# A graph network's first layer: three buffers of counts, two steps of counts in a row, and one bank for each kind of small result

## Chip, cores and metric

The kernel runs on one core of one Trainium2 chip. The metric is device time in microseconds (us), the median of the runs. An engine is named here by its role: TensorE (PE, and PEld for its weight loads), VectorE (DVE), ScalarE (ACT), GpSimd (POOL) and SyncE (SP).

## What is computed

A residual block on a graph of 6,250 nodes with 206,250 edges, sorted by target: `x + GNN(relu(layernorm(x)))`. The network has three layers of this form; layer 0 is 128 wide in and 256 out.

```python
def _mean_agg(x, src, dst, n):
    msg_sum = jax.ops.segment_sum(x[src], dst, num_segments=n)
    cnt = jax.ops.segment_sum(jnp.ones((src.shape[0], 1), x.dtype), dst, num_segments=n)
    return msg_sum / jnp.maximum(cnt, 1.0)

def _sage_conv(x, src, dst, Wl, bl, Wr):
    agg = _mean_agg(x, src, dst, x.shape[0])
    out = agg @ Wl.T + bl + x @ Wr.T
    return out
...
h = _sage_conv(x, src, dst, Wl0, bl0, Wr0)
h = jax.nn.relu(_batch_norm(h, gamma0, beta0))
...
return jax.nn.log_softmax(h, axis=-1)
```

## The kernel before

Layer 0 turns the edge list into a matrix of edge counts, and uses it at once. The 6,250 targets are cut into 25 blocks of 250 (`NB`, `BD`); a block's counts are a matrix of 6,250 sources by 250 targets, kept as 49 tiles of 128 sources (`NA`). Everything is timed by steps: block c has 13 steps (`NST`), and step `t = 13 c + i` makes the counts of ten pairs of targets. One pass over the steps is written for each engine, and each engine runs its own list in order; semaphores tie them.

- **hots** (VectorE, `dve_hot`, L879): one-hot rows of the edges of two steps, from the table `tab`. Four buffers.
- **cells** (TensorE, `pe_cells`, L1178): 20 small matmuls on 64 rows each, in pairs on the two halves of the array, count the edges of a step into PSUM. `cells` has two buffers of two banks; step t waits until the counts of step t - 2 have been read (`a_cells`).
- **cast** (ScalarE, L654): copies the counts of the step to the ring `blk` in SBUF.
- **sums** (TensorE, `pe_agg`, L1186): while block c is counted, the 98 matmuls (49 tiles, a high and a low part of the features) on all 128 rows sum block c - 1. Seven or eight of them follow the cells of each step. Blocks take turns on banks 2 and 3.
- **mean** (VectorE, `dve_mean`, L888) scales the finished sums of block c - 2 in step 4 of block c. **Product** (TensorE, `pe_linear0`, L1192 and L1194, each matmul in two passes): block c - 2, step 5, into bank 7. ScalarE reads it in step 7 (L698), and `dve_stats` (L974) takes statistics.
- **h0** (TensorE L1305, ScalarE L704): in step 10 of blocks 1 to 13, transposes of the input rows, also through bank 7.

The edges of a block are found ahead of time, in batches of four blocks, by `chores`, a table from step to task. For the batch that follows the one starting at step t0: samples, rows and windows, `firsts` at t0 + 31 (TensorE moves the first positions by one row, L1164), `ends` at t0 + 34 (VectorE, L761), then GpSimd's gathers, `shift` at t0 + 38 to 41 (L770), `place` (GpSimd), `table` at t0 + 47 (L796 to L800), and a `turn` for each block at t0 + 48 to 51: TensorE transposes the table of the block (L1155, L1156) into bank 4, and ScalarE copies it to `tab` (L618). The first hot of a block waits for its `tab`. The sums of weights (`pe_sizes`, `pe_inverse`) share bank 4 late in the layer.

Layers 1 and 2 reload the count blocks from DRAM and sum again.

## Time and profile before

| | us |
|---|---|
| median of 3 runs (lowest, highest) | 1469.84 (1466.01, 1471.47) |
| profiled execution | 1472.57 |
| its span, first to last instruction | 1470.8 |
| TensorE busy in it | 1364.2 |
| granted TensorE clock, mean | 0.988 |

A row of the profile has the time for which an engine worked on an instruction. TensorE's rows overlap: a matmul's row includes the time that its data need to pass through, and the next one starts long before it ends. How densely TensorE works is seen from the starts. The clock is given as a share of 2.4 GHz; 0.50 is 1.2 GHz. Blocks are named below by the block that is counted: block 12 begins at 296.6 us.

### The profile page before, as it was taken

Reading aid. Unit: us, or ns where it says so; the run is one execution under the profiler, and the core shown is the slowest. Engines: PE = TensorE matmul, PEld = TensorE weight load, DVE = VectorE, ACT = ScalarE, POOL = GpSimd, SP = SyncE. Lnnn points to the kernel's source line nnn. Section 1 sums busy time; section 2 is a strip of 40 time slices with the busy share of each in tenths; the row PEclk is TensorE's granted clock in tenths of the full one; section 3 lists DMA queues with packets and bytes.
Section 4 is the critical chain, followed back from the end, with each engine's and each line's share of the span. In section 5 each row is a group of like instructions: output and inputs, shape, how many; then the busy total and the mean of one; then the engine's idle time right before and its main releaser. Section 6 shows DMA issues by size and latency. Waiting matters only on the chain.

```text
span 1470.8 us, 31363 instructions
## 1 busy us (share of the span) xinstructions
PE 1364.2 (93%) x13653; PEld 836.6 (57%) x13653; DVE 581.4 (40%) x1081; ACT 518.2 (35%) x848; POOL 552.8 (38%) x562
## 2 busy tenths in 40 slices
PE   1398999999999999999999999999999999899997
PEld 0276777777777778664444444444447754444445
DVE  5976776777777972211111111102011211222223
ACT  4895878787776783440000000000000520000001
POOL 3422131303122110004666666665661026566650
PEclk9998999999999999999999999999999999999999
DMA  5234544545443542347666666665652688889983
GB/s 162 97 148 152 193 171 152 173 180 204 171 172 141 190 180 97 97 158 239 225 221 203 238 203 216 232 230 187 217 180 80 198 300 299 279 291 326 317 300 97
DMA packets 91989, 291.15 MB, mean 198 GB/s; under 512 B 17538, under 2 KB 53012, under 8 KB 88612
## 3 DMA queue, kind: packets, MB, share of 16 engines
q1 hardware_dynamic: 63596, 228.73, 43.8%
q0 software_dynamic: 21824, 55.44, 12.0%
q10 hardware_dynamic: 6424, 4.88, 1.1%
q8 instruction: 111, 1.82, 0.5%
q14 instruction: 34, 0.28, 0.1%
HBM read 197.78 MB, written 91.22 MB: 196 GB/s over the span
## 4 chain that ended last, share of the span: by engine, by line
PE 69%; POOL 9%; ACT 6%; issue 6%; DMA 5%; DVE 3%; another core or an unknown queue 2%; ACTq 0%; DVEq 0%; SPq 0%; POOLq 0%
PE bank L1609 21%; PE bank L1186 16%; POOL hots L518 9%; PE cells L1609 9%; PE cells L1178 8%; DMA hots<-table,src_i 4%; ACT ring L654 4%; PE bank L1862 2%; PE cells L1675 2%; PE cells L1219 2%; PE bank L1612 2%; PE bank L1192 1%; PE bank L1194 1%; PE cells L1687 1%
## 5 line engine op out<-in xcount | busy, mean ns | idle before, releaser
L518 POOL DMA_INDIRECT hots<-table,src_i x444 | 420.7, 948 | 464.9 <-DMA table<-parts 218.7
L1609 PE MATMUL bank<-ring,parts 128*128 128x500 f16 x2058 | 461.8, 374 | 0.0
L654 ACT CAST ring<-cells 128x980 f16<-128x980 f32 (+1 forms) x325 | 335.5, 1059 | 122.1 <-PE cells L1178 104.7
L1186 PE MATMUL bank<-ring,parts 128*128 128x250 f16 (+1 forms) x2450 | 325.6, 275 | 3.7 <-issue 1.7
L1609 PEld LDWEIGHTS bank<-ring,parts 128*128 128x128 f16 x2058 | 192.4, 96 | 225.0 <-issue 11.5
L879 DVE TENSOR_TENSOR hots<-iotas,tab 128x980 f16<-128x980 f16 (+3 forms) x262 | 248.4, 1000 | 48.6 <-ACT tab L618 25.3
L1186 PEld LDWEIGHTS bank<-ring,parts 128*128 128x128 f16 (+1 forms) x2450 | 218.0, 99 | 40.0 <-issue 3.8
L1609 PE MATMUL cells<-ring,parts 128*128 128x500 f16 (+1 forms) x980 | 215.9, 373 | 0.0
L725 ACT ACTIVATE agmg<-cells,isp 128x124 f32<-128x124 f32 x20 | 7.3, 364 | 475.5 <-PE cells L1228 249.0
L1609 PEld LDWEIGHTS cells<-ring,parts 128*128 128x128 f16 (+1 forms) x980 | 90.8, 96 | 112.9 <-issue 9.4
L1178 PE MATMUL cells<-hots 64*128 64x49 f16 x4670 | 110.2, 187 | 42.2 <-DVE hots L879 29.0
L1178 PEld LDWEIGHTS cells<-hots 64*128 64x128 f16 x4670 | 82.6, 96 | 97.6 <-issue 59.5
L470 POOL DMA_INDIRECT rows_i<-in_dst_rows_dram,row_i x25 | 35.0, 1399 | 180.7 <-DVE row_i L744 174.9
L1755 DVE SCALAR_TENSOR_TENSOR Z<-bank,vec,agm 128x250 f32<-128x250 f32 x40 | 17.3, 474 | 214.8 <-PE bank L1862 147.8
L1938 ACT ACTIVATE junk<-rows_i 128x128 f32<-128x128 f32 (+1 forms) x49 | 14.7, 300 | 232.0 <-DVE rows_i L1988 137.6
L879 DVE TENSOR_TENSOR parts<-iotas,tab 128x2560 f16<-128x2560 f16 (+1 forms) x88 | 83.1, 987 | 16.1 <-remote 9.3
L481 POOL DMA_INDIRECT parts<-in_pairs_dram,first_i x25 | 28.4, 1134 | 84.9 <-DVE first_i L751 79.4
L1639 ACT ACTIVATE Z<-Z,bnw 128x256 f32<-128x256 f32 (+2 forms) x76 | 45.9, 655 | 1.6 <-DVE bnw L1628 1.6
L1862 PE MATMUL bank<-Z,wr 128*128 128x250 f32 x200 | 46.0, 374 | 0.0
L1178 PE MATMUL cells<-parts 64*128 64x49 f16 x1580 | 37.2, 187 | 9.2 <-DVE parts L879 5.7
L1661 DVE TENSOR_TENSOR parts<-cells,parts 128x512 f16<-128x512 f32 (+2 forms) x26 | 17.3, 666 | 69.2 <-ACT parts L1655 69.2
L1178 PEld LDWEIGHTS cells<-parts 64*128 64x128 f16 x1580 | 27.7, 96 | 27.3 <-issue 18.7
(211 smaller groups left out, 979.9 us busy)
## 6 DMA issues: line engine op xcount, KB each, us to landing
ring<-c_blocks SPq DMA_DIRECT2D x120, 750.0 KB
c_blocks<-ring SPq DMA_DIRECT2D x25, 3062.5 KB
ring<-c_blocks SPq DMA_DIRECT2D x40, 812.5 KB
rcb<-rc_row SPq DMA_DIRECT2D x69, 125.0 KB
hots<-table,src_i POOLq DMA_INDIRECT x444
Z<-in_x_dram SPq DMA_DIRECT2D x4, 768.0 KB, 7.2
table<-parts SPq DMA_DIRECT2D x2, 1536.0 KB
table<-parts ACTq DMA_DIRECT2D x2, 1536.0 KB
```

Source lines behind the costliest of these rows:

```text
L470: pool.indirect_dma_start(out=rows_i[:, k, :], out_offset=None, in_=dst_rows, in_offset=bass.IndirectOffsetOnAxis(ap=row_i[:, c:c + 1], ax ...
L518: pool.indirect_dma_start(out=got[layer][:, 5 * (r % NGOT) + i, :], out_offset=None, in_=tables[layer], in_offset=bass.IndirectOffsetOnAxi ...
L654: act.copy(blk[c % 2][:, :, :].rearrange("p a (d g) -> p a d g", d=GD)[:, :, :, GPS * i:GPS * i + n], cells[t % 2][:, :, 0:n * NA].rearran ...
L879: ins = dve.tensor_tensor(o[:, 0:q, :, :], iota2[:, 0:w, :].unsqueeze(1).to_broadcast((P, q, w, 2)), place.unsqueeze(2).to_broadcast((P, q ...
L1178: ins = pe.matmul(cells[t % 2][:, h, NA * g:NA * g + NA], bs[HE * h:HE * h + HE, q0 + g // 2, :, g % 2], ps[HE * h:HE * h + HE, q0 + g // ...
L1186: return pe.matmul(bank[b][:, 0:BD], view[0:r, a, part, m * P:m * P + P], blk[s][0:r, a, :], start=(a, part) == (0, 0), stop=(a, part) == ...
L1219: ins = pe.matmul(b[32 * j:32 * j + 32, 0:rowf[layer]], g[:, 2 * tile + j // 2, :, j % 2], got[layer][:, 5 * (r % NGOT) + i, :], start=(ti ...
L1609: ins = pe.matmul(bank[b][:, 0:2 * BD].rearrange("p (s d) -> p s d", s=2), lhs, ring[0:r, :, BD * a:BD * a + BD], start=(a, part) == (0, 0 ...
L1612: ins = pe.matmul(bank[b][:, 0:BD], lhs, blk[slot_of[layer][orders[layer][js[0]]]][0:r, a, :], start=(a, part) == (0, 0), stop=(a, part) = ...
L1639: act.activation(Z[:, k, c0:c0 + w], Z[:, k, c0:c0 + w], ACT.Relu, bias=bnw[:, layer, 5, k:k + 1], scale=bnw[:, layer, 4, k:k + 1]).then_i ...
L1675: ins = pe.matmul(bank[t % 3][0:r, 256 * (a - 2 * t):256 * (a - 2 * t) + 256], Z[:, k, P * a:P * a + r], wl[1][:, k, :], start=(k == 0), s ...
L1862: ins = pe.matmul(bank[lin_bank1(b)][:, BD * m:BD * m + BD], wr[1][:, k, m * P:m * P + P], Z[:, k, BD * b:BD * b + BD], start=(k == 0), st ...
```

## The change

- `cells` has three buffers, and a step waits for the one three steps back. With them six banks are taken.
- All sums go to bank 6 (`AGG0`), in odd steps and the last: 15 after the cells of two steps, 8 after step 12.
- Products, turned tables, moved firsts, h0 and the sums of weights all go to bank 7 (`MISC0`). Before each, TensorE waits until all that the bank held has been read (`pe_bank_read`).
- The product of block b moves to step 0 of block b + 3, and ScalarE reads it in the same step. The mean moves from step 4 to step 2, the statistics to step 8, h0 from step 10 to step 6, and the fourth turn of a batch from step 12 to step 2 of the next block. The sums of weights move to steps 4 and 1.

```diff
+NCELL = 3
...
-                chores[t0 + 48 + k] = ("turn", q + 1, c)
+                chores[t0 + (48, 49, 50, 54)[k]] = ("turn", q + 1, c)
...
+    made0 = {(b + 3, 0): b for b in range(NB - 2)}
+    made0[NB, 5] = NB - 2
+    firsts_steps = [t for t, (what, _, _) in chores.items() if what == "firsts"]
+
+    def made_before(t):
+
+        return sum(NST * c + i < t for c, i in made0)
+
+    def turned_before(t):
+
+        return 1 + sum(k < t for k in turn_step.values())
+
+    def moved_before(t):
+
+        return 1 + sum(k < t for k in firsts_steps)
+
+    def h0_before(t):
+
+        return sum(NST * c + 6 < t for c in range(1, NG + 1))
...
-        cells = [ctx.enter_context(nc.psum_tensor(f"cells{k}", [P, 2, 512], F32)) for k in range(2)]
-        bank = [cells[0][:, 0, :], cells[0][:, 1, :]] + \
-            [ctx.enter_context(nc.psum_tensor(f"bank{i}", [P, 512], F32))[:, :] for i in (2, 3, 4)] + \
-            [cells[1][:, 0, :], cells[1][:, 1, :], ctx.enter_context(nc.psum_tensor("bank7", [P, 512], F32))[:, :]]
+        cells = [ctx.enter_context(nc.psum_tensor(f"cells{k}", [P, 2, 512], F32)) for k in range(NCELL)]
+        bank = [cells[k][:, j, :] for k in range(NCELL) for j in range(2)] + \
+            [ctx.enter_context(nc.psum_tensor(f"bank{i}", [P, 512], F32))[:, :] for i in (6, 7)]
...
-        def agg_bank0(c):
-            return (2, 3)[c % 2]
+        AGG0, MISC0 = 6, 7
...
-                                 cells[t % 2][:, :, 0:n * NA].rearrange("p d (g a) -> p a d g", g=n)).then_inc(a_cells, 1)
+                                 cells[t % NCELL][:, :, 0:n * NA].rearrange("p d (g a) -> p a d g", g=n)).then_inc(a_cells, 1)
+                    b = made0.get((c, i))
+                    if b is not None:
+                        act.wait_ge(t_lin, b + 1)
+                        if b == 0:
+                            act.wait_ge(p_lo, len(act_groups))
+                            act.wait_ge(v_lo, len(vec_groups))
+                        for m in range(2):
+                            act.activation(Z[:, m, BD * b:BD * b + BD], bank[MISC0][:, BD * m:BD * m + BD], ACT.Identity,
+                                           bias=bias[0][:, m:m + 1]).then_inc(a_z, 1)
...
+                    if c >= 2 and i == 2:
+                        dve_mean(c - 2, [AGG0], 1.0 / S0, c - 1)
...
-                    if c >= 2 and i == 4:
-                        dve_mean(c - 2, [agg_bank0(c - 2)], 1.0 / S0, c - 1)
-                    if c >= 3 and i == 1:
-                        dve_stats(0, c - 3)
-                    elif c == NB and i == 11:
-                        dve_stats(0, c - 2)
+                    b = made0.get((c, i - (8 if c < NB else 4)))
+                    if b is not None:
+                        dve_stats(0, b)
...
+        def pe_bank_read(t):
+
+
+            pe.wait_ge(a_tab, turned_before(t))
+            pe.wait_ge(v_last, moved_before(t))
+            if made_before(t):
+                pe.wait_ge(a_z, 2 * made_before(t))
+            if h0_before(t):
+                pe.wait_ge(a_h0, h0_before(t))
...
-            pe.wait_ge(v_last, ends_before(c))
-            if c >= 1:
-                pe.wait_ge(a_tab, c)
-            pe.transpose(bank[4][:, 0:P], wrk[:, 1, k, :], ident)
-            pe.transpose(bank[4][:, P:2 * P], wrk[:, 2, k, :], ident).then_inc(t_turn, 1)
-
-        def pe_ends(q, tabs):
+            if c:
+                pe_bank_read(turn_step[c])
+            else:
+                pe.wait_ge(v_last, 1)
...
-            if t >= 2:
-                pe.wait_ge(a_cells, t - 1)
+            if t >= NCELL:
+                pe.wait_ge(a_cells, t - NCELL + 1)
...
+                    b = made0.get((c, i))
+                    if b is not None:
+                        pe.wait_ge(v_mean, b + 1)
+                        pe_bank_read(t)
+                        pe.wait_ge(v_wr0, 1)
+
+                        if c >= NB - 2:
+                            pe.wait_ge(v_sums, min(c - NB + 3, 2))
+                        if c == NB:
+                            pe.wait_ge(v_isp, 2 if i == 0 else 3)
+                        pe_linear0(b)
...
-                        if i == 0:
+                        if i == 1:
                             pe.wait_ge(a_cells, NST * c)
-                            if c >= 3:
-                                pe.wait_ge(v_mean, c - 2)
-                        upto = len(work) * (i + 1) // NST
+                            if c >= 2:
+                                pe.wait_ge(v_mean, c - 1)
+
+                        upto = len(work) * (i + 1) // NST if i % 2 or i == NST - 1 else done
                         for a, part in work[done:upto]:
                             if c == 1:
                                 parts_here(pe, group_of[a])
-                            ins = pe_agg((c - 1) % 2, small, 0, a, part, agg_bank0(c - 1))
+                            ins = pe_agg((c - 1) % 2, small, 0, a, part, AGG0)
...
-                    if c >= 2 and i == 5:
-                        b = c - 2
-                        pe.wait_ge(v_mean, b + 1)
-                        pe.wait_ge(a_h0, min(c - 1, NG))
-                        pe.wait_ge(v_wr0, 1)
-                        if b:
-                            pe.wait_ge(a_z, 2 * b)
-                        pe_linear0(b)
-                    if 1 <= c <= NG and i == 10:
+                    if 1 <= c <= NG and i == 6:
```

TensorE's list where block 11 passes into block 12, before. Cells are the counts, bank 2 and 3 the sums of blocks 10 and 11.

```order
L1178 MATMUL cells1<-hots 128x49 x10
L1186 MATMUL bank2<-ring,parts 128x250 x8
L1178 MATMUL cells0<-parts 128x49 x20
L1186 MATMUL bank3<-ring,parts 128x250 x7
L1178 MATMUL cells1<-parts 128x49 x20
L1186 MATMUL bank3<-ring,parts 128x250 x8
L1178 MATMUL cells0<-hots 128x49 x20
L1186 MATMUL bank3<-ring,parts 128x250 x7
L1178 MATMUL cells1<-hots 128x49 x20
L1186 MATMUL bank3<-ring,parts 128x250 x8
L1178 MATMUL cells0<-hots 128x49 x20
L1186 MATMUL bank3<-ring,parts 128x250 x7
```

The same place after; `bank6` has the sums, `bank7` the product.

```order
L1205 MATMUL cells2<-hots 128x49 x10
L1213 MATMUL bank6<-ring,parts 128x250 x8
L1205 MATMUL cells0<-parts 128x49 x20
L1219 MATMUL bank7<-Z,wr0 128x250
L1221 MATMUL bank7<-agm,wl0 128x250
L1219 MATMUL bank7<-Z,wr0 128x250
L1221 MATMUL bank7<-agm,wl0 128x250
L1205 MATMUL cells1<-parts 128x49 x20
L1213 MATMUL bank6<-ring,parts 128x250 x15
L1205 MATMUL cells2<-hots 128x49 x20
L1205 MATMUL cells0<-hots 128x49 x20
L1213 MATMUL bank6<-ring,parts 128x250 x15
```

The sums of two steps now stand together, and the product of block 9 stands between the cells of steps 0 and 1.

TensorE's list around the turns of block 12 (steps 9, 10 and 11), before. `bank4<-cf,parts` is a turn, `bank7<-cf,Z` h0.

```order
L1178 MATMUL cells1<-parts 128x49 x20
L1155 MATMUL bank4<-cf,parts 128x128
L1156 MATMUL bank4<-cf,parts 128x128
L1186 MATMUL bank3<-ring,parts 128x250 x8
L1178 MATMUL cells0<-hots 128x49 x20
L1155 MATMUL bank4<-cf,parts 128x128
L1156 MATMUL bank4<-cf,parts 128x128
L1186 MATMUL bank3<-ring,parts 128x250 x7
L1305 MATMUL bank7<-cf,Z 128x128 x4
L1178 MATMUL cells1<-hots 128x49 x20
L1155 MATMUL bank4<-cf,parts 128x128
L1156 MATMUL bank4<-cf,parts 128x128
```

The same turns after.

```order
L1205 MATMUL cells0<-parts 128x49 x20
L1182 MATMUL bank7<-cf,parts 128x128
L1183 MATMUL bank7<-cf,parts 128x128
L1213 MATMUL bank6<-ring,parts 128x250 x15
L1205 MATMUL cells1<-hots 128x49 x20
L1182 MATMUL bank7<-cf,parts 128x128
L1183 MATMUL bank7<-cf,parts 128x128
L1205 MATMUL cells2<-hots 128x49 x20
L1182 MATMUL bank7<-cf,parts 128x128
L1183 MATMUL bank7<-cf,parts 128x128
L1213 MATMUL bank6<-ring,parts 128x250 x15
```

Between the second and the third turn there is one run of cells, where there were cells and sums.

VectorE's list over step 12 of block 10 and the first steps of block 11, before. `agm` is the mean, `st` the statistics, `off` to `firsts` the windows of the next batch.

```order
L974 BN_STATS st<-Z 128x6 x2
L879 TENSOR_TENSOR hots<-iotas,tab 128x2560
L879 TENSOR_TENSOR hots<-iotas,tab 128x980
L879 TENSOR_TENSOR hots<-iotas,tab 128x2560
L879 TENSOR_TENSOR hots<-iotas,tab 128x980
L749 TENSOR_SCALAR off<-s 128x4
L751 SCALAR_TENSOR_TENSOR first_i<-row_i,off 128x4
L753 SCALAR_TENSOR_TENSOR firsts<-row_i,off 128x4
L888 SCALAR_TENSOR_TENSOR agm<-bank,rcb 128x250
L879 TENSOR_TENSOR parts<-iotas,tab 128x2560
```

And after.

```order
L900 TENSOR_TENSOR hots<-iotas,tab 128x2560
L900 TENSOR_TENSOR hots<-iotas,tab 128x980
L900 TENSOR_TENSOR hots<-iotas,tab 128x2560
L900 TENSOR_TENSOR hots<-iotas,tab 128x980
L909 SCALAR_TENSOR_TENSOR agm<-bank,rcb 128x250
L900 TENSOR_TENSOR hots<-iotas,tab 128x2560
L900 TENSOR_TENSOR hots<-iotas,tab 128x980
L770 TENSOR_SCALAR off<-s 128x4
L772 SCALAR_TENSOR_TENSOR first_i<-row_i,off 128x4
L774 SCALAR_TENSOR_TENSOR firsts<-row_i,off 128x4
L900 TENSOR_TENSOR parts<-iotas,tab 128x2560
```

The mean stands one hot earlier, ahead of the window's instructions, and the statistics are no longer between the first hots.

## Rows read from the trace of the kernel before

**Rows 1.** The page of the kernel before: span, and busy time by engine.

```profile
span 1470.8 us, 31363 instructions
PE 1364.2 (93%) x13653; PEld 836.6 (57%) x13653; DVE 581.4 (40%) x1081; ACT 518.2 (35%) x848; POOL 552.8 (38%) x562
```

**Rows 2.** Busy time by stretch: start:end, length, engines, clock, DMA share, GB/s.

```profile
0.00:65.83 65.83, 10.25 (x280) 8.16 (x281) 47.87 (x138) 37.62 (x69) 25.15 (x34) 1.00 0.40 113
65.83:539.07 473.24, 452.60 (x8294) 344.43 (x8293) 358.68 (x538) 367.91 (x482) 105.81 (x83) 0.97 0.46 171
575.00:1470.80 895.80, 865.60 (x4600) 454.35 (x4599) 161.90 (x373) 96.71 (x279) 420.72 (x444) 0.99 0.65 219
```

**Rows 3.** Timeline, block 12: start, length, engine, line, operation, idle time before.

```profile
300.40 0.44 PE L1178 MATMUL cells<-hots 64*128 64x49 f16 x20
300.77 1.03 PE L1186 MATMUL bank<-ring,parts 128*128 128x250 f16 x8
301.74 0.44 PE L1178 MATMUL cells<-hots 64*128 64x49 f16 x20
302.12 0.93 PE L1186 MATMUL bank<-ring,parts 128*128 128x250 f16 x7
302.97 0.33 PEld L1178 LDWEIGHTS cells<-hots 64*128 64x128 f16 x20 [0.21 <-issue]
302.97 0.44 PE L1178 MATMUL cells<-hots 64*128 64x49 f16 x20
```

**Rows 4.** TensorE's cells as a group (60 to 600 us), then early runs and a product.

```profile
L1178 PE MATMUL cells<-hots 64*128 64x49 f16 x4500 | 105.4, 186 | 18.2 <-ACT ring L654 7.1 <-DVE hots L879 6.4 <-issue 3.6
...
22.64 1.01 PE L1178 MATMUL cells<-parts 64*128 64x49 f16 x40 [2.57 <-DVE parts L879]
26.94 0.60 PE L1178 MATMUL cells<-hots 64*128 64x49 f16 x20 [3.28 <-DVE hots L879]
...
305.07 0.58 PE L1192 MATMUL bank<-Z,wr 128*128 128x250 f32 x2
305.49 0.58 PE L1194 MATMUL bank<-agm,wl 128*128 128x250 f32 x2
```

**Rows 5.** Busy time in blocks 1, 9, 20 and 23 (columns as in rows 2).

```profile
65.83:86.56 20.73, 18.67 (x357) 14.09 (x356) 20.56 (x29) 19.81 (x32) 5.23 (x3) 1.00 0.29 104
234.79:254.23 19.44, 18.86 (x367) 14.58 (x361) 13.10 (x22) 17.86 (x24) 1.14 (x2) 1.00 0.43 158
461.12:480.64 19.52, 19.47 (x370) 15.09 (x364) 18.35 (x36) 15.18 (x19) 1.34 (x1) 1.00 0.42 170
519.03:539.07 20.04, 18.73 (x364) 14.40 (x359) 16.43 (x25) 18.83 (x22) 2.85 (x2) 1.00 0.43 165
```

**Rows 6.** Waits of TensorE, 60 to 575 us: total us, times, longest.

```profile
PE cells L1178 <- ACT ring L654: 7.7, 22, 0.7
```

**Rows 7.** Timeline of the turns in block 12: ScalarE's copy and cast, TensorE's wait.

```profile
311.30 0.41 ACT L618 CAST tab<-bank 128x256 f16<-128x256 f32 x1
311.91 1.09 ACT L654 CAST ring<-cells 128x980 f16<-128x980 f32 x1 [0.20 <-PE cells L1178]
...
315.45 0.30 PE L1155 MATMUL bank<-cf,parts 128*128 128x128 f32 x1 [0.16 <-ACT tab L618]
```

**Rows 8.** Timeline of TensorE and VectorE in blocks 11 and 12.

```profile
273.94 0.41 DVE L888 SCALAR_TENSOR_TENSOR agm<-bank,rcb 128x250 f32<-128x250 f32 x1
...
280.85 0.38 PE L1164 MATMUL bank<-firsts,cf 128*127 128x4 f32 x2
...
281.27 0.16 DVE L761 TENSOR_SCALAR last_i<-bank 127x4 uint32<-127x4 f32 x1 [2.74 <-PE bank L1164]
...
286.28 0.29 DVE L770 TENSOR_SCALAR parts<-parts,cf 128x128 f32<-128x128 int32 x1 [2.14 <-issue]
...
302.47 0.69 DVE L800 SCALAR_TENSOR_TENSOR parts<-parts 128x512 f32<-128x512 int32 x1
...
310.17 0.33 PE L1155 MATMUL bank<-cf,parts 128*128 128x128 f32 x1
```

**Rows 9.** TensorE's stall in block 11, and the stretch at half clock behind it.

```profile
287.53 0.21 PE L1178 MATMUL cells<-hots 64*128 64x49 f16 x2 [0.51 <-issue]
288.25 0.35 PE L1178 MATMUL cells<-hots 64*128 64x49 f16 x13 [0.52 <-issue]
...
289.70:293.11 3.41, 3.41 (x52) 2.36 (x53) 3.41 (x8) 2.92 (x5) 0.00 (x0) 0.50 0.00 0
```

More of the change, by code:

```diff
@@ L617, in act_turn @@
                 act.wait_ge(v_hot, NHB * (c - NTAB + 1))
-            act.copy(tab[:, c % NTAB, :, :].rearrange("p v g -> p (v g)"), bank[4][:, 0:2 * P]).then_inc(a_tab, 1)
+            act.copy(tab[:, c % NTAB, :, :].rearrange("p v g -> p (v g)"), bank[MISC0][:, 0:2 * P]).then_inc(a_tab, 1)
         def relus_upto(g):
@@ L953, in dve_spread @@
             dve.wait_ge(t_sums, layer)
-            dve.tensor_scalar(sums.bitcast(F32), bank[4][:, 0:F], 2.0 ** 15 * 1.01, 1e-30,
+            dve.tensor_scalar(sums.bitcast(F32), bank[MISC0][:, 0:F], 2.0 ** 15 * 1.01, 1e-30,
                               ALU.mult, ALU.max).then_inc(v_own, 1)
@@ L1235, in pe_sizes @@
             for k in range(2):
-                ins = pe.matmul(bank[4][:, 0:F], ones[:, :], spread_words(layer, k).bitcast(F32), start=(k == 0), stop=(k == 1))
+                ins = pe.matmul(bank[MISC0][:, 0:F], ones[:, :], spread_words(layer, k).bitcast(F32), start=(k == 0), stop=(k == 1))
             ins.then_inc(t_sums, 1)
@@ L1254, in pe_last_linear @@
             pe.wait_ge(p_tot, 1)
-            pe.matmul(bank[6][:, 0:2], ones[0:GPB, :], tot[0:GPB, NB:NB + 2], start=True, stop=False)
-            pe.matmul(bank[6][:, 0:2], ones[:, :], gt[:, 0:2], start=False, stop=True).then_inc(t_tot, 1)
+            pe.matmul(bank[5][:, 0:2], ones[0:GPB, :], tot[0:GPB, NB:NB + 2], start=True, stop=False)
+            pe.matmul(bank[5][:, 0:2], ones[:, :], gt[:, 0:2], start=False, stop=True).then_inc(t_tot, 1)
             pe.wait_ge(v_mean, NB)
```

74 lines of the change are left out of this document (33 added, 41 removed).

## Prediction

> **What bounds the kernel now.** I read the split of the span first. Layer 0's steady part, from 65.83 us to 539.07 us, is 473.2 us of the 1470.8 us span; TensorE is busy 452.6 us of it, VectorE 358.7 and ScalarE 367.9 [rows 1, 2]. The reader should see that TensorE is the long pole there, and that both other engines are within a quarter of it. The 65.8 us ahead of it hold only 10 us of matmuls, and the 895.8 us of layers 1 and 2 run code that the change leaves alone, apart from the names of banks. So everything is decided between 65.8 and about 575 us.
>
> "Busy" hides something, since a matmul's row includes its latency. So I read the matmuls in order of time [rows 3]. Runs of sums start at 300.77, cells at 301.74, sums at 302.12, cells at 302.97 us. A step with eight sums lasts 1.34 us (300.40 to 301.74) and one with seven 1.23 us; a sum therefore costs 0.107 us, and what is left of the step is 1.23 - 7 x 0.107 = 0.48 us. Twenty cell matmuls span 0.44 us to the end of the last, and one lasts 0.186 us [rows 3, 4], so the last starts 0.26 us behind the first, and twenty cost 0.27 us. The other 0.21 us is neither sums nor cells: it is the two changes, from matmuls on all 128 rows to pairs on 64 and back. The weight loads show one side of it, 0.21 us of idle time ahead of the cells, waiting for nothing that the profile names [rows 3].
>
> The Trainium skill (TensorE: Matmul & The Clock Gate, "Wait — 56ns, not 53.3ns?") says that matmuls never start closer together than about 25 ns. By that figure twenty cells would take 0.50 us, my estimate from the page, the changes of kind nothing, and a merge would save nothing. The row decides otherwise: 0.26 us for nineteen starts is 14 ns each, since two halves of the array work side by side.
>
> **What the change saves.** Before, each of 13 steps in a block has one run of cells and one of sums. After, the sums of two steps follow two runs of cells. I counted the runs in the two instruction orders: 314 runs of cells become 220. From the fourth block of counts on (block 3, 22 blocks), a block has 8 runs in place of 13, plus one wherever something shares the step between two cells: the transposes of h (11 blocks), the turn at step 10 (5), the turn at step 2 (5), the weight sums (3). The product also parts the cells of steps 0 and 1, which is in the 8. 22 x 5 - 24 = 86; block 2 gives 5, block 1 gives 3. In block 1 VectorE is busy 20.56 us of 20.73 [rows 5], so these three save nothing. 91 x 0.20 = 18.2 us, if the second run of cells is as fast as the first. Forty in a row are in the trace only early: 1.01 us, where twenty take 0.60 [rows 4]. Less one latency of about 0.2 us that is 21 ns per start in both, so a longer run is not slower for its length. Were 21 ns the price of the second run at the full clock too, it would cost 0.41 us, not 0.27, and a merge would save 0.06: 5.5 us in all. That is the lower bound; I take 0.20.
>
> **What it adds on TensorE's path.**
> - Three turns, at steps 9, 10 and 11, now share one bank with the products. From one turn to the next there are two runs of cells or less. Turn 11 comes right behind turn 10 and one run of cells: from turn 10's start 0.25 us, 0.20, 0.27 and 0.1, so 0.8 us. ScalarE must in that time finish the cast of step 10, which it starts some 0.25 us behind its cells, and only then copy the table: 1.0 us of cast and 0.4 of copy [rows 7], which ends 1.6 us after turn 10's start. TensorE waits 0.8 us. Before, a run of seven or eight sums stood between the turns and the wait shown was 0.16 us [rows 7]. Five batches: +4.0 us. Bounds: nothing, if ScalarE is ahead, to 1.5 us each, if the cast of step 9 is late too.
> - The table must be ready for turn 9. In the third batch, from "firsts" on TensorE at 280.85 us to the turn at 310.17 us is 29.3 us; VectorE, with the gathers it waits for, needs from 281.27 to 303.16 us, 21.9 us. So it was done 7.0 us early [rows 8]. After, TensorE's stretch loses one product (4 x 0.42 = 1.7 us, [rows 4]; two lie in it now, one then), about seven switches (1.4), the half-clock stretch (1.7 of its 3.4) and the stall inside the cells (1.4), if these do not come back [rows 8, 9]: 23.1 us. VectorE's chain drops one pair of statistics (0.7 us), but its "firsts" come one mean and one hot later, so the gathers for the window heads end about 1.3 us later and push the tails' gathers: 22.5 us. The margin of 7.0 us shrinks to 0.6. A chain that is 1 us late in some batches: 5 x 0.5 = +2.5 us. What is queued behind a late turn is all of TensorE's block.
> - Blocks that are nearly full on another engine. VectorE has 18.35 us of work in the block from 461 us, ScalarE 18.83 in that from 519 us [rows 5]. TensorE's block would shrink from 19.5 to 18.6 us, so these and their neighbour give back about 2 us.
> - Products, moved from step 5 of the next block to step 0 of the one after, cost the same 1.7 us. They now stand between the last sum of a block and the first of the next. That covers the mean, which with one bank of sums must be made before the next block's sums begin: 0.41 us of VectorE [rows 8] against cells 0.37, product 1.7 and cells 0.3. VectorE asks for it right behind one hot of 2.0 us, which it will mostly have finished. I cost the single bank at nothing; without the product as cover it would be about 0.5 us x 23 = 11 us.
> - ScalarE waits in step 0 for that product, some 0.7 us. It casts at about 1.0 us a step against a pair of 2.33 us, and the third buffer carries it. The block with samples holds 17.86 us of its work [rows 5], under 18.4. The waits of the cells for it, 7.7 us in 22 waits [rows 6], should shrink by some 2 us, since the product's gap lets it catch up.
>
> Sum: -18.2 + 4.0 + 2.5 + 2 - 2 = -11.7 us. The profiled execution took 1472.57 us, 1.8 more than its span, and would become 1460.9. The median of the runs is 1469.84, 2.7 us lower; from it the change gives 1458 us. What a measurement can tell from no change is about 0.5%, 7.3 us: below 1462.5 is faster, above 1477.2 slower.
>
> **The rivals.**
> 1. All of the saving is kept: ScalarE runs ahead at the turns, VectorE's chain is in time. The waits of both vanish: 1469.8 - 18.2 - 2 = 1450 us. For it: VectorE is 7.0 us early now. Against it: the turns' own arithmetic. 0.15.
> 2. The gain is taken back. Either the second run of cells costs 0.41 us (5.5 us saved, 6.5 added: 1471), or the clock takes it. The granted clock was 0.50 for 3.41 us at 289.70, just behind a stall of 1.7 us inside a run of cells [rows 9]; half of the stretch, 1.7 us, is lost. One more such stretch in each batch is 5 x 1.7 = 8.5 us: 1467. For it: the turns' wait of 0.8 us is new in each. Against it: 0.8 us is half of the stall that preceded the fall. The same skill page ("A second HAM failure mode: psum-queue depth-cycling") says that frequent short idle times between groups of matmuls make the clock fall again and again; that would give the 1467 us of this case too. No stretch here shows a fall behind short waits alone. 0.24 in all.
> 3. Slower: VectorE's chain from "firsts" over the gathers to the table becomes the path. Its margin is 0.6 us by my sum. It decides once it is late by 5 us a batch: 5 x 5 = 25 us against 11.7 gives 1483 us. For it: each of the links waits for the next, and a gather takes 5.0 us from the indices at 281.3 to the shift at 286.28 [rows 8]. Against it: most of the chain is fixed, and 5 us is more than any link in it could lengthen by. 0.08.
> That the merge does nothing at all is excluded by the instruction order.
>
> **How the numbers follow.** My forecast, 1451 to 1463 us around 1458, has 0.53; with rival 1 at 0.15 that is 0.68 for faster; rival 2 is the 0.24 for within 0.5%; 0.08 for slower. The range leaves out the slower case and the last of both others: 1448 to 1471 us.
>
> **What the profile after would show.** In the matmuls by time, pairs of cell runs 0.27 us apart and a pair of steps in about 2.33 us; if the second run takes 0.4, rival 2. Waits of turns for the table copy of about 0.8 us, one in each batch. Blocks of about 18.5 us where they were 19.5. VectorE's table ending within 1 us of turn 9. The granted clock at one half in about as many stretches (four within layer 0 now). The prediction is wrong if layer 0 ends less than 7 us or more than 20 us earlier, or if layers 1 and 2 move by over 2 us.

## The result, and the profile after it

The changed kernel takes 1471.85 us (median of 25 runs) where the kernel before takes 1466.06 us (25 runs beside it): a ratio of 1.004, 95% interval 1.0027 to 1.0054. It is slower by 0.4%, inside the bound of 0.5% within which the prediction speaks of no change, and 14 us above the 1458 us forecast. Part of these 14 us is the base: the kernel before has 1466.06 us over 25 runs, not the 1469.84 from which the forecast was made. The change itself was to bring -11.7 us and brought +5.8. A second series gave 1477.04 against 1469.45 us, 1.0059 (1.0039 to 1.0079), or +7.6 us. The profiled execution took 1470.63 us for its span of 1468.9 us.

The saving itself is there. This is the page of the kernel after, and its stretches (start:end, length, then busy time of TensorE, weight loads, VectorE, ScalarE, GpSimd, the clock, DMA share, GB/s):

```profile
span 1468.9 us, 31433 instructions
PE 1348.4 (92%) x13653; PEld 842.4 (57%) x13653; DVE 581.0 (40%) x1081; ACT 513.2 (35%) x848; POOL 558.4 (38%) x562
```

```profile
65.83:539.07 473.24, 436.93 (x8316) 350.23 (x8315) 357.59 (x536) 363.19 (x480) 112.68 (x84) 0.98 0.46 171
65.00:575.00 510.00, 472.19 (x8796) 380.37 (x8797) 372.29 (x571) 379.08 (x501) 112.68 (x84) 0.98 0.47 172
575.00:1468.90 893.90, 867.02 (x4601) 454.72 (x4600) 161.80 (x374) 96.83 (x279) 420.90 (x444) 0.99 0.65 219
```

The same stretch of the kernel before, for the second of these rows:

```profile
65.00:575.00 510.00, 489.18 (x8798) 374.77 (x8792) 372.46 (x572) 384.25 (x501) 106.97 (x84) 0.98 0.47 172
```

TensorE does the same matmuls of layer 0 in 472.2 us of busy time where it needed 489.2: 17.0 us less. Yet the last product of layer 0 starts at 571.4 us where it started at 571.2. What was saved as busy time came back as idle time. Who is waited for stands in the waits of TensorE, 66 to 575 us (engine, tile, line, releaser: us in total, times, longest), after:

```profile
PE cells L1205 <- issue: 17.9, 27, 2.6
PE cells L1205 <- DVE hots L900: 5.1, 4, 2.0
PE bank L1182 <- issue: 4.2, 6, 0.8
PE cells L1205 <- ACT ring L675: 3.8, 7, 1.4
PE bank L1213 <- issue: 3.2, 5, 1.1
PE bank L1335 <- issue: 2.8, 2, 1.4
```

and before, in the same stretch:

```profile
PE cells L1178 <- ACT ring L654: 7.7, 22, 0.7
PE cells L1178 <- issue: 6.2, 13, 0.5
PE bank L1186 <- issue: 1.7, 4, 0.7
```

The waits for ScalarE shrank as the prediction said [rows 6]. The growing entry is "issue", a wait for nothing that the profile names: 6.2 us in 13 became 17.9 in 27. I listed the gaps between starts of matmuls, less the usual distance, in order. Most of those that nothing named explains are of two kinds.

**Groups of 0.6 to 0.7 us.** TensorE in block 7 while GpSimd gathers the tails (timeline: start, length, engine, line, operation, idle time before):

```profile
201.47 0.49 PE L1205 MATMUL cells<-hots 64*128 64x49 f16 x16
202.47 0.30 PE L1205 MATMUL cells<-hots 64*128 64x49 f16 x5 [0.51 <-issue]
203.21 0.25 PE L1205 MATMUL cells<-hots 64*128 64x49 f16 x4 [0.44 <-issue]
203.95 0.28 PE L1205 MATMUL cells<-hots 64*128 64x49 f16 x4 [0.49 <-issue]
```

```profile
198.88 0.94 POOL L512 DMA_INDIRECT parts<-in_pairs_dram,last_i  x1 [1.11 <-DVE last_i L782]
...
203.03 0.94 POOL L512 DMA_INDIRECT parts<-in_pairs_dram,last_i  x1 [0.30 <-issue]
```

Four or five cells run, then nothing for half a microsecond, over and over, until the last gather is done. The kernel before has this too. In the first batch both kernels have a long row of such gaps (116 to 123 us). Behind 150 us the kernel before has one or two in a batch, as at 287.53 and 288.25 us [rows 9]; now there are four or five in three of the four batches.

**Single stalls at a fixed instruction number.** I numbered TensorE's rows of the trace from the start (weight load, matmul and semaphore rows alike). Stalls of 0.4 to 2.8 us stand at number 194 to 196 modulo 256: 12.9 us in 12 after, 1.5 us in 3 before. These counts go by the number alone. One of the twelve (0.66 us at 370.44) stands in a row of the first kind, and one of the three before (at 335.60) is a wait for ScalarE. One in block 8, at number 6084 = 23 x 256 + 196:

```profile
221.92 0.23 PE L1205 MATMUL cells<-hots 64*128 64x49 f16 x4
223.02 0.39 PE L1205 MATMUL cells<-hots 64*128 64x49 f16 x16 [0.88 <-issue]
```

The trace also has packets of 16384 bytes on a queue that it calls "instruction", 71 between 66 and 575 us. The trace doesn't say for which engine they are, but they fit TensorE's numbers: taken in order, each number 194 + 256 k in layer 0 (k = 2 to 72) has one packet of its own ahead of it. I took that packet for each. Here are seven numbers, k = 23, 26 ... 41, one a block (the gap is from start to start):

```
                      k = 23     26     29     32     35     38     41
before: packet starts  221.2  240.9  262.8  283.0  304.4  325.5  347.1
  us to number 194      2.61   3.00   2.33   2.21   3.74   3.11   2.20
  gap there, us            -      -   0.64      -      -      -   0.62
after:  packet starts  220.7  241.6  261.3  283.2  304.4  325.3  345.1
  us to number 194      2.34   2.28   2.43   2.37   2.21   2.36   3.14
  gap there, us         1.06   0.54   1.62   1.10   1.23   0.53      -
```

At none of these does number 194 run less than 2.2 us behind the packet; over all 71 numbers after, the smallest distance is 2.17 us, and where TensorE stands there for over 0.35 us (but for the one at 370.44) it goes on 2.2 to 2.4 us behind the packet. Before, TensorE came there 2.2 to 3.7 us behind it and mostly did not notice; after, it comes earlier and stands.

### The profile page after: what moved, and what is told of

Same layout as the page of the kernel before. It is cut to its first block, busy times and chain, and to the rows that moved or that the text cites. A ratio compares the mean times of both kernels' runs of the same rounds, so it can differ in the third digit from the quotient of the medians.

```text
span 1468.9 us, 31433 instructions
## 1 busy us (share of the span) xinstructions
PE 1348.4 (92%) x13653; PEld 842.4 (57%) x13653; DVE 581.0 (40%) x1081; ACT 513.2 (35%) x848; POOL 558.4 (38%) x562
## 4 chain that ended last, share of the span: by engine, by line
PE 57%; issue 18%; POOL 10%; DMA 8%; ACT 3%; DVE 3%; another core or an unknown queue 2%; ACTq 0%; DVEq 0%; SPq 0%; POOLq 0%
PE cells L1640 28%; PE bank L1213 8%; POOL hots L539 7%; PE bank L1640 4%; DMA rows_i<-in_dst_rows_dram,row_i 3%; PE cells L1205 3%; DMA hots<-table,src_i 3%; PE cells L1706 3%; PE cells L1246 2%; PE cells L1643 2%; PE cells L1718 2%; POOL parts L512 1%; PE bank L1893 1%; PE bank L2068 1%
## 5 line engine op out<-in xcount | busy, mean ns | idle before, releaser
L1640 PE MATMUL cells<-ring,parts 128*128 128x500 f16 (+1 forms) x2548 | 645.2, 374 | 0.1
L1640 PEld LDWEIGHTS cells<-ring,parts 128*128 128x128 f16 (+1 forms) x2548 | 239.6, 96 | 286.6 <-issue 22.7
L1213 PE MATMUL bank<-ring,parts 128*128 128x250 f16 (+1 forms) x2450 | 302.1, 275 | 3.2 <-issue 3.2
L1213 PEld LDWEIGHTS bank<-ring,parts 128*128 128x128 f16 (+1 forms) x2450 | 230.0, 99 | 36.5 <-issue 4.2
L1640 PE MATMUL bank<-ring,parts 128*128 128x500 f16 (+1 forms) x490 | 182.5, 372 | 0.0
L1205 PE MATMUL cells<-hots 64*128 64x49 f16 x4670 | 100.0, 187 | 50.5 <-DVE hots L900 32.9
L1640 PEld LDWEIGHTS bank<-ring,parts 128*128 128x128 f16 (+1 forms) x490 | 47.0, 96 | 52.4
L909 DVE SCALAR_TENSOR_TENSOR agm<-cells,isp,rcb 128x250 f32<-128x250 f32 x53 | 22.9, 473 | 114.1 <-issue 93.5
L1692 DVE TENSOR_TENSOR parts<-cells,parts 128x512 f16<-128x512 f32 (+2 forms) x38 | 25.6, 674 | 102.0 <-ACT parts L1686 102.0
L2017 DVE TENSOR_REDUCE sm<-cells 128x2 f32<-128x256 f32 (+1 forms) x25 | 10.4, 417 | 104.4 <-PE cells L2079 66.7
L1706 PE MATMUL cells<-wl,Z 128*128 128x256 f32 (+1 forms) x196 | 46.8, 382 | 0.0
```

Source lines behind the costliest of these rows:

```text
L1205: ins = pe.matmul(cells[t % NCELL][:, h, NA * g:NA * g + NA], bs[HE * h:HE * h + HE, q0 + g // 2, :, g % 2], ps[HE * h:HE * h + HE, q0 + g ...
L1213: return pe.matmul(bank[b][:, 0:BD], view[0:r, a, part, m * P:m * P + P], blk[s][0:r, a, :], start=(a, part) == (0, 0), stop=(a, part) == ...
L1640: ins = pe.matmul(bank[b][:, 0:2 * BD].rearrange("p (s d) -> p s d", s=2), lhs, ring[0:r, :, BD * a:BD * a + BD], start=(a, part) == (0, 0 ...
L1706: ins = pe.matmul(bank[t % 3][0:r, 256 * (a - 2 * t):256 * (a - 2 * t) + 256], Z[:, k, P * a:P * a + r], wl[1][:, k, :], start=(k == 0), s ...
```

## The experiments

Two theories stood at the start. **A:** a run of 40 cells takes 80 instructions in about half a microsecond, and they don't come that fast where their supply is slow. **B:** the other parts of the change (turns in one bank, the new order of transfers) took the gain.

The kernel before was timed again in each series: 1459.47, 1458.28 and 1469.45 us. So a run is compared by its ratio to the kernel before in its own series, and not with a time of another series. Each timed run also has a mean granted clock. (1 - mean clock) x time is my estimate of what half clock cost, if TensorE is the bottleneck while it lasts; it is called the clock's cost below.

### The sums behind each step again, all else changed

```
-  upto = len(work) * (i + 1) // NST if i % 2 or i == NST - 1 else done
+  upto = len(work) * (i + 1) // NST if i else done
```

> The changed kernel with all of its moves, three buffers and shared banks, but the sums in every step from step 1 on (15, then 7 or 8). Theory A (the long run of cells uses TensorE's instructions faster than they are brought, and that ate the saving): the stalls inside runs, 25.6 us in the profile of the changed kernel against 11.4 before, fall back to about 12; switches rise by about 18 us; the time ends within 5 us of the changed kernel, near 1470 to 1476 us. Theory B (the other moves, such as the gather behind the store, ate it): these stay, so the time rises by nearly the whole 18 us of switches, to about 1487 us.

Measured: 1459.04 us against 1459.47, 0.9998 (0.9976 to 1.0021). The three buffers, one bank of sums and one of products, by themselves, cost nothing and bring nothing, to 0.2%; the merge on top of them costs the 0.4 to 0.6%. Theory B's 18 us did not come. Theory A had expected this run within 5 us of the changed kernel; it is 0.4 to 0.6% below it, 6 to 9 us. Its waits of TensorE, 66 to 575 us:

```profile
PE cells L1205 <- issue: 11.5, 22, 1.9
PE bank L1213 <- issue: 1.9, 5, 0.5
PE cells L1205 <- DVE hots L900: 1.2, 1, 1.2
```

The third buffer took away nearly all the waits for ScalarE (7.7 us in 22 fell to 1.2 in 2), and yet the time is that of before: the single stalls at 194 to 196 were 8.2 us in 10 here. So these do not come with the merge alone.

### The merge alone, on the kernel before

```
-  upto = len(work) * (i + 1) // NST
+  upto = len(work) * (i + 1) // NST if i % 2 or i == NST - 1 else done
```

> The kernel before with the sums of two steps in a row and nothing else changed: two buffers of counts, two banks of sums, products and turns where they were. The second run of cells of a pair then waits for the cast of the step two back. Theory A: few switches saved net of stalls inside runs, 1460 to 1470 us, with more than 20 us inside runs. Theory B: the merge is good by itself, 1450 to 1457 us, and its stalls inside runs stay near 11 us. If ScalarE's casts with two buffers bound it: 1475 us or more, with waits of cells for the ring far over the 7.7 us of before.

Measured: 1477.83 us, 1.0132 (1.0091 to 1.0173). With two buffers TensorE waits 19.7 us in 35 for ScalarE's casts, and single stalls are 9.4 us in 8. The clock fell too (mean 0.987 against 0.994, 9.9 of the 18.4 us). The merge needs the third buffer.

### ScalarE reads the gathered rows later

```
-  14, (17, 19, 22, 24))
+  14, (20, 22, 24, 26))
```

> The changed kernel, with ScalarE's reads of the gathered rows of a batch in steps 20, 22, 24 and 26 in place of 17, 19, 22 and 24. In the changed kernel ScalarE waited 13.2 us for the gather in four waits, and TensorE 1.4 to 2.1 us behind each. If that gather, caught behind the 3 MB store of counts, is a loss: these waits go, 5 to 7 us less, about 1465 us. If it only hides another wait: within 2 us of the changed kernel.

It aims at a wait that I had not foreseen. ScalarE, after:

```profile
346.35 0.51 ACT L631 ACTIVATE junk<-rows_i,cf 128x256 f16<-128x256 int32 x1 [3.40 <-DMA rows_i<-in_dst_rows_dram,row_i]
```

Its casts stand behind it, and TensorE stood 2.0 us. By the packets, the first gather of rows ran from 336 us, just ahead of the 3 MB store of counts, in the kernel before; after, the store starts at 336.5 and the gather's packets follow from 341 us on, though GpSimd had issued it at 334.69. Measured: 1471.14 us against 1459.47, 1.0091 (1.0063 to 1.0119). The waits for rows are gone, but stalls inside the runs rose from 25.6 us to 37.3: what one mend gives, the stalls took. Theory B's wait is real, but removing it brought nothing; both numbers expected (about 1465 us, or within 2 us of the changed kernel) were missed. Where the time went shows in the clock: in this profile TensorE is at half clock for 37.5 us of layer 0, against 20.5 after, and the mean clock of the timed runs is 0.985 against 0.994 before, a clock's cost of 14 us where 11.7 were lost. Why a later read leads to more stalls is not shown.

### Turns two steps apart

```
-  chores[t0 + (48, 49, 50, 54)[k]] = ("turn", q + 1, c)
+  chores[t0 + (48, 50, 54, 56)[k]] = ("turn", q + 1, c)
```

> The changed kernel with the turns of a batch at steps 9 and 11, and 2 and 4 of the next block, in place of 9, 10, 11 and 2, so that sums stand between any two. The wait of 0.74 us for the table copy in five batches goes, and five switches: 4 to 5 us less, about 1467 us. If the wait only hides another (the table late, instructions late): within 2 us of the changed kernel.

Measured: 1460.41 us, 1.0008 (0.9992 to 1.0024). The 0.74 us at five turns are gone, 3.7 us, and the ratio is lower than the changed kernel's by 0.3 to 0.5%, 5 to 7 us. Most of this was expected (4 to 5 us).

### All instruction numbers moved by 32

```
   pe.wait_ge(d_const, 16)
+  for _ in range(8):
+      pe.matmul(bank[5][:, 0:P], ident, ident, start=True, stop=True)
```

> The changed kernel with eight extra products (the identity with itself, into a bank that nothing reads then) once at the start of layer 0, ahead of the first block. They take under 2 us of TensorE while it has nothing to do; all instructions behind them get numbers that are higher by 32 (four to each, since each is in 32-bit floats and runs as several passes) and lie 32 instructions later in the instruction memory. Theory A (TensorE's instruction supply stalls inside long runs of cells): the nine single stalls of 0.4 to 2.8 us, which stand at instruction number 194 to 196 modulo 256 in the trace of the changed kernel, stay at that number, the extra ones counted, and so move to other places of the program, about 32 instructions earlier; their sum may be anything from 2 to 15 us, and the time 1466 to 1476. Rival (the stalls belong to a place of the program, a semaphore or a transfer that the profile does not name): they stay in the same blocks and steps, at numbers shifted by 32.

Measured: 1470.22 us against 1458.28, 1.0076 (1.0056 to 1.0096). Ten single stalls, 13.8 us, all at 194 to 196 modulo 256 with the extra ones counted. In the trace after, number 9154 stood in the sums right behind cell 3160; now it is at cell 3146, 32 rows earlier in the program, and the stall went with the number. None stands 32 numbers further on. The rival is out: the stall belongs to the instruction's number, that is its place in the instruction stream, and not to a place of the program. The time of this run says less: in its profile the extra products are followed by 58 us at half clock, from 11.7 us on, which no other profile here has.

### Merge off in the blocks of the tails; and rows read later too

```
-  if i % 2 or i == NST - 1 else done
+  if (i % 2 or i == NST - 1 or (c % 4 == 3 and i)) else done
```

> The changed kernel with the turns at 48, 50, 54 and 56 (as in the run with turns apart), and with the sums behind each step, as before, in the blocks of counts with number 3 modulo 4: those in which GpSimd gathers the tails and in which TensorE stalled about 0.7 us after every 8 to 12 instructions. Theory A: in these blocks the runs of cells are short again; the stalls of 0.7 us fall from four or five to one or two a batch (5 x 3 x 0.7 = 10 us), and against that about five merges a batch of 0.2 us are given up in blocks that did not gain from them: below the run with turns apart and below the kernel before by 0 to 10 us, 1450 to 1460 on a chip where the kernel before has 1460. Rival (these stalls come by themselves, whatever the order of sums and cells): as the run with turns apart, or up to 5 us slower.

> The kernel with turns apart and the merge off in the blocks of the tails, and with ScalarE's reads of the gathered rows at steps 20, 22, 24, 26 in place of 17, 19, 22, 24. ScalarE waited 13.2 us in four rows for that gather, and TensorE 1.1 to 2.1 us behind it in three batches. Theory B (the new order of gather and store of counts takes the gain back): 3 to 6 us below the same kernel without the later reads, and faster than the kernel before. Theory A: no more than 2 us either way, since reads put later alone did not help the changed kernel and the instruction supply takes what is won.

Both have the turns apart. The first: 1456.33 us against 1458.28, 0.9986 (0.9971 to 1.0002), which is not clear of no change; its groups of gaps, behind 150 us, are 6.3 us in 12 (10.8 in 17 with the turns apart alone), a gain of 4.5 us where 10 were hoped for. The second, with the later reads: 1465.4 us, 1.0056 (1.004 to 1.0071), groups 15.7 us in 23. Beside its own base the later read has cost 0.3 to 0.5% the first time (1.0091 against 1.0040 and 1.0059) and 0.7% the second; theory B's hope for it is refuted. Here too the clock carries the loss: its cost is 9.4 us more than in the first run, and the time 9.1 us more.

### Three steps merged

```
-  if i == 1:
+  if i == 2:
       pe.wait_ge(a_cells, NST * c)
...
-  upto = len(work) * (i + 1) // NST if i % 2 or i == NST - 1 else done
+  upto = len(work) * (i + 1) // NST if i % 3 == 2 or i == NST - 1 else done
```

The waits ahead of a block's first sums move with these sums.

> The changed kernel with three steps merged, not two: runs of up to 60 cells (120 instructions), then the sums of three steps. Suspected cost doubled. Theory A (a long run of cells uses its instructions faster than they arrive): the stalls inside runs grow from 25.6 us to over 40 us, and the time to 1480 us or more, though another 44 changes of kind are saved (about 9 us). Rival (each change of kind saved is worth 0.2 us, and the changed kernel's loss lies in its other moves): 1460 us or less, unless ScalarE's casts, now without a spare buffer, hold the cells; then waits of cells for ScalarE grow instead by over 20 us, the stalls for nothing that the profile names stay at 25 us.

Measured: 1489.45 us, 1.0218 (1.0203 to 1.0233). Layer 0 ends only at 596.9 us. The waits of TensorE up to 575 us:

```profile
PE cells L1205 <- issue: 25.1, 39, 1.6
PE bank L1182 <- issue: 8.7, 12, 2.2
```

Fewer changes of kind, more waits for nothing named. Stalls inside runs were 36.3 us (25.6 after; over 40 was expected, so the size was guessed too high). Waits for ScalarE stayed small (6.4 us), so the rival's excuse does not hold. The longer the run of cells, the more the supply takes. But the stalls inside runs are only 10.7 us of the 25.5 by which layer 0 is longer than after. Half clock in layer 0 is 54.6 us against 20.5, which by itself would be worth 17 us, and the turns wait 8.7 us in place of 4.2.

### Six spare gathers in blocks that have none

```
+  if t % NST == 5 and t // NST in (5, 9, 13, 17):
+      pool_spare(t // NST // 4 - 1, t)
```

The function added issues six indirect gathers into a spare tile. By the packets of the trace each moves 128 bytes a partition, twice what is said below.

> The changed kernel with six extra gathers by GpSimd, 64 bytes for each of 128 partitions into a tile that nothing reads, in four of the blocks that have no gather of their own (numbers 5, 9, 13, 17, from step 5 on). Theory A, its second part (while GpSimd makes the descriptors of a row of gathers, TensorE's instructions come late, some 8 to 12 in 0.7 us): groups of three to six stalls of 0.65 to 0.7 us appear in these four blocks, which had none; their lengths grow by 2 to 4 us each, the kernel by 8 to 16 us. Rival (the groups of stalls belong to something else in the blocks of windows and tails, such as VectorE's or ScalarE's work there): the four blocks stay within 0.5 us of 18.5 and the kernel within 3 us.

Measured: 1491.32 us against 1469.45, 1.0167 (1.0126 to 1.0208). GpSimd gathers from 157.70 to 166.8 us, and TensorE:

```profile
162.91 0.23 PE L1218 MATMUL cells<-hots 64*128 64x49 f16 x4 [0.52 <-issue]
164.32 0.27 PE L1218 MATMUL cells<-hots 64*128 64x49 f16 x4 [1.18 <-issue]
165.76 0.24 PE L1218 MATMUL cells<-hots 64*128 64x49 f16 x3 [1.17 <-issue]
166.51 0.28 PE L1218 MATMUL cells<-hots 64*128 64x49 f16 x5 [0.51 <-issue]
```

```profile
152.14:177.33 25.19, 21.35 (x369) 16.64 (x363) 13.49 (x22) 18.10 (x26) 10.30 (x8) 0.86 0.46 130
```

The same block of the changed kernel, without them:

```profile
151.65:170.12 18.47, 18.47 (x368) 14.96 (x362) 12.73 (x22) 17.58 (x26) 2.05 (x1) 1.00 0.43 152
```

25.19 us for 18.47: 4.9 us of stalls, and 6.8 us at half clock that came with them. Groups of five, five and seven gaps appear in three of the four blocks, two gaps in the fourth (1.4 and 0.7 us); the blocks are 6.7, 5.8, 6.5 and 3.7 us longer, three of them by more than the 2 to 4 us expected. Against the changed kernel of the same series (1477.04) the run is 14.3 us longer, within the 8 to 16 expected, and 6.9 us of that is the clock's cost. This is the clearest result of the case: gathers by GpSimd slow TensorE's instructions, though little data moves then (12 GB/s from 162 to 164 us and 21 from 164 to 166.8). The DMA engines still hold packets in that time (a share of 0.42, then 0.12), so the run does not tell whether it is the making of the descriptors or the gathers' packets that do it.

### The merge in two of four blocks

```
+  if (i % 2 or i == NST - 1 or (i and c % 4 > 1 and c < NB - 2)) else done
```

> The changed kernel with the turns at 48, 50, 54, 56, and the sums of two steps merged only in blocks of counts with number 0 or 1 modulo 4 and in the last ones; behind each step, as before, in the blocks in which the rows (2 modulo 4), the windows and the tails (3 modulo 4) are gathered. Theory A (the merge gains where nothing slows the instruction supply, and loses elsewhere): the run with the merge off in the tails' blocks alone was at 0.9986 of before; the blocks with rows, 20.4 us there and 19.4 before, give back up to 1 us each: 1 to 5 us below it, 0.995 to 0.998 of before. Rival (single stalls at fixed instruction numbers, which no such choice avoids, decide): within 1 us of before.

With the turns apart. Measured: 1459.85 us against 1469.45, 0.9941 (0.9919 to 0.9964). It is faster than both kernels, and by a little more than the 0.995 to 0.998 expected; its rival (within 1 us of before) is out. Layer 0 ends at 559.7 us, 8.7 us ahead of the mean of both profiles of the kernel before. Not all of this is the merge: half clock in layer 0 is 10.2 us in this profile, against 23.9 and 13.7 before, and the clock's cost in the timed runs is 2.7 us less of 9.6. The merge now stands, but for the edges, only where GpSimd gathers nothing. Waits of TensorE, 66 to 575 us:

```profile
PE cells L1205 <- issue: 14.5, 27, 3.0
PE bank L1213 <- issue: 3.5, 6, 1.0
PE cells L1205 <- DVE hots L900: 2.5, 2, 1.4
PE cells L1205 <- ACT ring L675: 2.4, 3, 1.2
```

### Both kernels profiled again

> The kernel before, unchanged, for a second profile of it: how much one profile differs from another of the same kernel. Theory A, its first part: single stalls at instruction numbers 194 to 196 modulo 256 were 3 and 1.5 us in its profile, 12 and 12.9 us in that of the changed kernel, but 10 and 8.2 us in the changed kernel with the sums behind each step, which takes the same time as before. If the merge makes them, this profile has 2 to 5 again and 1 to 4 us; if they vary from one execution to the next, whatever the order, it may have about 10.

> The changed kernel, unchanged, beside the others of this call on one chip: the ratio to before again 1.003 to 1.009 by both theories. Its second profile tells how steady the parts are: groups of 0.65 to 0.7 us stalls in the tails' blocks again in each (about 14 behind 150 us, 9 us in all), single stalls at 194 to 196 again about 12, TensorE's stall of 1.5 to 2 us behind the rows again.

Second profiles: before, span 1463.0 us, layer 0 ends at 565.6; changed, 1470.1 and 574.0. Single stalls: 4 and 2.6 us before (3 and 1.5 the first time), 13 and 16.6 us after (12 and 12.9). In two profiles of each kernel they are steady, so they belong to the kernel and not to the execution. Groups behind 150 us: 8 and 5.0 us before (8 and 5.1), 16 and 10.8 after (14 and 9.3).

## Why the prediction was wrong

**The step that failed** is the sum's first term, "91 x 0.20 = 18.2 us, if the second run of cells is as fast as the first", taken as 18.2 us off the end. Price and count were right. Over all undisturbed pairs at full clock, 40 cells and 15 sums take 2.357 us from start to start, two separate steps 1.230 + 1.339 = 2.569: 0.21 us a merge, and 17.0 us less busy time in all (20.1 in the second pair of profiles). What failed is that nothing else in the sum asked how fast TensorE's instructions come. I even held the evidence: [rows 9] are two gaps of 0.5 us inside a run of 20 cells, waiting for "issue", and I used them only for the clock behind them and for a gain of 1.4 us in the table's margin. The runs showed in its place stalls of +12.7 us at fixed instruction numbers and +5.0 us beside GpSimd's gathers; with the sums behind each step again the loss is gone (0.9998). Layer 0 was to end 7 to 20 us earlier; it ends 4.3 us later.

Means of two profiles of each kernel, for the end of layer 0 (568.4 before, 572.7 after, +4.3 us):

| term | predicted | measured |
|---|---|---|
| changes of kind saved (busy time, -17.0 and -20.1) | -18.2 | -18.6 |
| turns wait for the copy | +4.0 | +3.7 (5 x 0.74; 1.3 and 1.1 us of such waits before are not taken off) |
| table late | +2.5 | 0: no turn waits for VectorE |
| blocks full on VectorE or ScalarE | +2 | about +4: cells waiting for hots, 5.1 and 3.0 us, nearly none before |
| cells wait less for ScalarE | -2 | -3.8 (7.7 and 6.8 to 3.8 and 3.1) |
| single stalls at 194 to 196 | none | +12.7 (1.5 and 2.6 to 12.9 and 16.6) |
| groups of gaps at GpSimd's gathers | none | +5.0 (5.1 and 5.0 to 9.3 and 10.8) |
| sum | -11.7 | +3.0 |

The wait for rows (TensorE stood 1.5, 2.0 and 1.5 us) is in the fourth line: the cells were then waiting for a hot. The terms overlap at the edges and some are left out: half clock in layer 0 (18.8 us before and 20.5 after, in the mean of the profiles) adds about 0.9, a wait ahead of h0 at 113.8 us 1.4. So the closeness of 3.0 to 4.3 is partly luck; the two large new terms are not in doubt. Layers 1 and 2 took 898.5 us before and 896.8 after, as predicted unmoved; the timed runs differ by 5.8 and 7.6 us, the profiles' spans by -1.9 and +7.1, which one execution's spread of some 5 us allows.

**Turns.** Right in mechanism and size:

```profile
311.24 0.33 PE L1182 MATMUL bank<-cf,parts 128*128 128x128 f32 x1
...
311.37 1.08 ACT L675 CAST ring<-cells 128x980 f16<-128x980 f32 x1 [0.33 <-PE cells L1205]
...
312.33 0.38 ACT L639 CAST tab<-bank 128x256 f16<-128x256 f32 x1
...
312.78 0.14 PEld L1182 LDWEIGHTS bank<-cf,parts 128*128 128x128 f32 x1 [0.85 <-issue]
```

1.54 us from turn to turn where 1.6 was predicted. The profile calls it "issue", since the copy's end and the turn's start lie close; with the turns apart it vanished.

**Clean blocks.** 18.47, 18.56 and 18.54 us at 151.65, 318.60 and 502.23 us, as predicted (18.5). But the 19.44 from which I came [rows 5] is block 9, and these are blocks 5, 13 and 22. The same three took 19.28, 18.95 and 18.91 us before, so they gained 0.8, 0.4 and 0.4 us, and not 0.9: a hit of the number that is partly luck. Of blocks 1 to 23 only 5, 17, 22 and 23 are free of stalls over 0.35 us.

**The rivals.** The second, "the gain is taken back", came true in its result, 1467 to 1471, and at most in part by its causes. The first is out: the second run of cells is as fast as the first. The second, the clock, is open in size. In the profiles half-clock time within layer 0 was 23.9 and 13.7 us before, 20.5 and 20.5 after, less than one stretch of 3.4 more. In the timed runs of the second series, however, the mean clock is 0.987 against 0.991 (9 and 16 runs), a clock's cost of 18.5 us against 13.6: 4.9 of the 7.6 us lost. So the clock took between 1 and 5 us, and not one stretch in each batch behind a turn (8.5 us). The rule of the Trainium skill that I set beside it (TensorE: Matmul & The Clock Gate, "A second HAM failure mode: psum-queue depth-cycling") is not what took most of the gain: the stalls themselves cost 17.7 us, against 1 to 5 for the clock. In the run with spare gathers, where TensorE stands 19 times more in four blocks, half-clock time rose to 47.8 us, and with the later reads and three steps merged to 37.5 and 54.6; there it does agree that frequent short idle times bring the lower clock.

What I should have weighed is another page. In the trace after, TensorE stands for 0.4 to 2.8 us where it would reach number 194 of 256 sooner than 2.2 to 2.4 us behind that number's packet. The Trainium skill (Runtime: NRT & Kernel Launch, "Instruction fetch mechanics") says that instructions arrive in blocks of 16 KiB, 256 of them, and that crossing such a block is mostly hidden. The size agrees with the packets and with the spacing of the stalls; "mostly hidden" does not hold here, where 256 of TensorE's rows take about 7 us on average: 12.9 us show in layer 0.

**Left open.** Why the packet of about one page in three starts so late (in the table after, when TensorE is at number 94 to 166 of the same count, and at the longest stall, at 470.97 us, only when it already stood at 193; for most others between -95 and 45), and why the changed order without the merge already has ten such stalls against three or four before. A block is some 767 rows, three pages, so the late one falls at the same place of each block; what at that place delays it I did not find. Which resource GpSimd's gathers and TensorE's instructions share was not tried. Nor is it explained why reading rows later brings more stalls and more time at half clock, or how much of each loss is the stalls' own and how much the clock that fell behind them.

## What to carry to other kernels

Merging short runs of TensorE saves what the changes of kind cost, 0.21 us here, only if the longer run's instructions are there: runs of small matmuls (7 ns an instruction here) use them up several times faster than the long ones between which they stood (53 ns), and the long ones, as I read it, are what lets the supply catch up (three steps merged had more stalls than two; nothing here tests it alone). So before merging, list TensorE's gaps that wait for "issue" and see at which instruction numbers and beside which work of GpSimd they stand; if there are any inside the short runs, merge only away from them. Where busy time falls as forecast and the span does not, sum the gaps by kind first, and the time at half clock beside them.

## What the runs showed of the hardware

- While GpSimd works off a row of indirect gathers (most take 0.94 to 0.96 us each), TensorE gets 8 to 12 instructions in 0.7 us, beginning 4 to 11 us behind the first gather and until 0.7 us behind the last; sums at 53 ns an instruction hardly show it, cells at 7 ns stop. Spare gathers put into quiet blocks brought it there. The gathers of rows, 1.7 to 2.0 us each, brought few.
- TensorE stalls at number 194 to 196 of each 256 instructions if it would come there less than 2.2 to 2.4 us behind the 16384-byte instruction packet that goes with that number; up to 3.7 us were lost at one (second profile of the changed kernel, 178.79 us).
- A change between pairs of matmuls on 64 rows and matmuls on 128 rows costs 0.21 us for both ways; each way is taken as half.
- A gather of 4096-byte packets that was issued at 334.69 us, 1 us ahead of a 3 MB store on another queue, got its first packet at 341 us, behind most of the store, and its reader waited 3.4 us; in the kernel before its packets went ahead of the store, and the reader did not wait.
- Where TensorE stalled more than in the changed kernel (25.6 us inside runs, 20.5 us at half clock in layer 0), it was at half clock for longer, though not in proportion: 37.3 and 37.5 us with the later reads, 40.1 and 47.8 with spare gathers, 36.3 and 54.6 with three steps merged, each in one profile.
